# Cross attention in pairs of heads: key map applied to the context, 64-row scores side by side, latents in the loop

### Which function is being tuned?

```python
q_hk = (hidden_q @ Wq.T).reshape(b, s, H, K)
q_big = jnp.einsum('bshk,hkq->bshq', q_hk, w_kc_q)
kv_rope = kv_c * cos[None] + _rotate_half(kv_c) * sin[None]
q_r = jnp.einsum('bshq,hqr->bhsr', q_big, W_qr)
k_r = jnp.einsum('bld,hdr->bhlr', kv_rope, W_kr)
scores = jnp.einsum('bhsr,bhlr->bhsl', q_r, k_r)
attn = jax.nn.softmax(scores, axis=-1)
ctx_c = jnp.einsum('bhsl,bld->bhsd', attn, kv_rope)
ctx_lat = jnp.einsum('bhsd,hkd->bshk', ctx_c, w_kc_kv)
out = ctx_lat.reshape(b, s, H * K) @ Wo.T
```

### What does the change do?

The key map is no longer multiplied into the queries. For each pair of heads and each row it is multiplied with the context (`keys`, a bank of 128 rows: 64 of each head), and the scores are taken from 64 rows of each, the two heads in turn into two banks. VectorE copies the scores out of the banks and takes the maxima of the chunks; one exponential covers 2048 positions. The latents are formed in the loop, a head at a time, 128 queries wide. The splits of the context's rows move from POOL (low part) and from DVE (a half of the high part) to DVE and ACT. The order in a pair:

```diff
 query_projection:
-                        mm = product(pe, q_bank[:, :], fold_hi[:, c, :], fold_lo[:, c, :],
+                        mm = product(pe, q_bank[p % 2][:, :], fold_hi[:, c, :], fold_lo[:, c, :],
-                    absorbed(p)
-                    key_map(p)
-                    result(p)
 cross_attention, PE:
+                def keys(g, u, c, row):
+                    if type(g) is not int or 4 * g + c > 0:
+                        pe.wait_ge(kr_lo_ready, 4 * g + c)
+                    for d in range(CT):
+                        mm = product(pe, k_bank[:, :], wkr_hi[u][:, d, :], wkr_lo[u][:, d, :],
                                      kt_hi[:, d, cols], kt_lo[:, d, cols], d == 0, d == CT - 1)
+                def scores(g, u, c):
+                    pe.wait_ge(kr_lo_ready, 4 * g + c + 1)
+                    pe.wait_ge(scores_out, 4 * g + c)
+                    for k, m, first, last in ((qs_hi, kr_hi, True, False), (qs_hi, kr_lo, False, False),
+                                              (qs_lo, kr_hi, False, True)):
+                        for i in range(2):
+                            rows = slice(i * R, (i + 1) * R)
+                            mm = pe.matmul(s_bank[i][:, :], k[u][rows, :], m[c % 2][rows, :],
+                                           start=first, stop=last)
+                def step(g, b, p, u, kind):
+                    turn(g, 0, 0)
+                    turn(g, 0, 1)
+                    keys(g + 1, v, 0, None)
+                    turn_out(g - 1, 1)
+                    turn(g, 0, 2)
+                    latent(g - 1, 1, v)
+                    turn(g, 0, 3)
+                    for c in range(LQ):
+                        mix(g, 0, c, row)
+                        turn(g, 1, c)
+                        scores(g + 1, v, c)
+                        if c < LQ - 1:
+                            keys(g + 1, v, c + 1, None)
+                    mix(g, 1, 0)
+                    turn_out(g, 0)
+                    mix(g, 1, 1)
+                    mix(g, 1, 2)
+                    latent(g, 0, u)
+                    mix(g, 1, 3)
 ACT, from the loop over c on:
+                    for c in range(LQ):
+                        hi_chunk(g, 1, c)
+                        if c < LQ - 1:
+                            keys_hi(g + 1, c + 1)
+                    normalised(g, 0, u)
+                    if b >= 2:
+                        scale_tile(g, 1)
+                    exponentials(g + 1, 0)
+                    out_copied(g, 0)
+                    exponentials(g + 1, 1)
+                    latent_out(g, 0, b, p)
+                    stage(g + 2, *pair_ahead(b, p, 2), u)
+                    if kind == "row_end":
+                        for q in range(LQ):
+                            rows_hi(b + 1, q)
+                    normalised(g, 1, u)
 DVE, likewise:
+                def scores_kept(g, c):
+                    for i in range(2):
+                        ins = dve.tensor_scalar(probs[i][:, c * W:(c + 1) * W], s_bank[i][:, :], 1.0, None,
+                                                ALU.mult, ALU.max, accum_out=cmax[i][:, c:c + 1])
+                    for c in range(LQ):
+                        lo_chunk(g, 1, c)
+                        scores_kept(g + 1, c)
+                        if c < LQ - 1:
+                            keys_lo(g + 1, c + 1)
+                        if b < 2 and c in (0, 2):
+                            largest(g, c // 2)
+                        if b >= 2 and c < 3:
+                            rounding(g, 0, c)
+                    maxima(g + 1)
+                    ...
 middle:
-                latents.tensor(pe)
-                pe.wait_ge(latents.ready, H)
```

More of the change, by code:

```diff
@@ L493, in _, with cross_attention @@
                 turn.vector(dve, 1)
-                key_map(0)
-                queries_out(0)
                 mix_out(1)
-                result(0)
                 fold_out(1)
[L499 to L509, removed]
+                for p in range(1, NP - 1):
+                    mix_out(p + 1)
+                    fold_out(p + 1)
+def cross_attention(nc, mem, rope, q_lat, lat, ctx_dram, wkr_dram, wkv_dram, ffn_dram, w_max, w_scale, w_inv,
+                    ffn8_dram):
+    NP = H // 2
+    NS = B * NP
     with ExitStack() as own:
@@ L521, in cross_attention @@
         kn = sb("kn", [P, LT, 2 * DC], F32R)
-        probs = sb("probs", [P, L])
+        probs = two("probs", [P, L])
         pt_hi, pt_lo = sb("pt_hi", [P, LT, S], F32R), sb("pt_lo", [P, LT, S], F32R)
[L524 to L527, removed]
+        wkr = sb("wkr", [P, CT, 2 * R])
@@ new lines, in cross_attention @@
+        wkr_hi, wkr_lo = two("wkr_hi", [P, CT, 2 * R], F32R), two("wkr_lo", [P, CT, 2 * R], F32R)
+        kr_hi, kr_lo = two("kr_hi", [P, W], F32R), two("kr_lo", [P, W], F32R)
+        qs_hi, qs_lo = two("qs_hi", [P, S], F32R), two("qs_lo", [P, S], F32R)
+        wkv = two("wkv", [P, 2, CT, K])
+        mixed, turned_out = two("mixed", [P, DC]), sb("turned_out", [P, CT, S])
+        cmax, neg_max, total = two("cmax", [P, LQ]), two("neg_max", [P, 1]), two("total", [P, 1])
+        inv = [two(f"inv{i}_", [P, 1]) for i in range(2)]
@@ L552, in steps, with pair_ahead, ahead_exists @@
         def steps(engine, step):
[L553 to L569, removed]
-            for b in range(B):
-                with engine.Fori(0, H // 2 - 1) as k:
-                    step(H * b + 2 * k + 1, b, 2 * k + 1, 1, "inside")
-                    step(H * b + 2 * k + 2, b, 2 * k + 2, 0, "inside")
-                if b < B - 1:
-                    step(H * b + H - 1, b, H - 1, 1, "row_end")
-                    step(H * b + H, b + 1, 0, 0, "row_start")
-            step(H * B - 1, B - 1, H - 1, 1, "end")
-        def query_rows(b, h):
-            return q_abs[:, :, bass.ds(h, 1), bass.ds(b * S, S)].rearrange("p c one s -> p c (one s)")
+            for b in range(B):
+                step(NP * b, b, 0, 0, "row_start" if b else "start")
+                with engine.Fori(0, 2) as k:
+                    step(NP * b + 2 * k + 1, b, 2 * k + 1, 1, "inside")
+                    step(NP * b + 2 * k + 2, b, 2 * k + 2, 0, "inside")
+                for p in (5, 6):
+                    step(NP * b + p, b, p, p % 2, "inside")
+                step(NP * b + 7, b, 7, 1, "row_end" if b < B - 1 else "end")
+        def pair_ahead(b, p, n):
+            return (b, p + n) if type(p) is not int or p + n < NP else (b + 1, p + n - NP)
+        def ahead_exists(g, n):
+            return type(g) is not int or g + n < NS
         def chunk(c):
-            return c // LQ, slice((c % LQ) * W, (c % LQ + 1) * W)
+            return c % CT, c // CT, slice(c // CT * W, (c // CT + 1) * W)
         with nc.Block() as block:
@@ L604, in store @@
-                def store(t):
-                    sp.wait_ge(rounded_ready, t + 1)
-                    sp.dma_start(ffn8_dram[t, :, :], rounded[:, :].bitcast(F32)).then_inc(stored, 16)
-                latents.sync_first(sp)
-                for n in range(2):
-                    sp.dma_start(w_tile[n][:, :], ffn_dram[n, :, :]).then_inc(w_in[n], 16)
-                next_row(0)
-                with sp.Fori(0, H) as n:
-                    for u in range(2):
-                        after_seen(n, u, 2 * n + u + 2)
@@ L615, in _, with load_keys @@
[L615 to L627 removed]
+                def load_keys(g, p):
+                    sp.dma_start(wkr[:, :, :], wkr_dram[p, :, :, :]).then_inc(wkr_in, 16)
@@ new lines, in load_values, with load_tile @@
+                def load_values(g, p, u):
+                    sp.dma_start(wkv[u][:, :, :, :], wkv_dram[p, :, :, :, :]).then_inc(wkv_in[u], 16)
+                def load_tile(tile, u):
+                    sp.dma_start(w_tile[u][:, :], ffn_dram[tile, :, :]).then_inc(w_in[u], 16)
+                def step(g, b, p, u, kind):
+                    if ahead_exists(g, 2):
+                        sp.wait_ge(wkr_lo_ready, g + 2)
+                        load_keys(g + 2, pair_ahead(b, p, 2)[1])
+                    if ahead_exists(g, 1):
+                        if kind != "start":
+                            sp.wait_ge(lat_summed, 2 * g)
+                        load_values(g + 1, pair_ahead(b, p, 1)[1], 1 - u)
+                    if b < 2:
+                        for j in range(4):
+                            sp.wait_ge(w_seen, 4 * g + j + 1)
+                            if type(g) is int and 4 * g + j + 2 >= 2 * FT:
+                                load_tile(j - 2, j % 2)
+                            else:
+                                load_tile(4 * g + j + 2, j % 2)
+                    else:
+                        for j in range(2):
+                            t = 2 * g - 2 * 2 * NP + j
+                            if type(t) is not int or t + 2 < FT:
+                                sp.wait_ge(scaled_ready, 2 * t + 2)
+                                load_tile(t + 2, j)
```

(271 more changed lines are left out.)

434 lines of the change are left out of this document (94 added, 340 removed).

### Where does the old version spend its time?

One profiled execution on the slowest core, in us unless ns is written; L12 is line 12 of the kernel. 1 busy time (PEld: TensorE's weight loads), 2 busy tenths in 40 slices (PEclk: granted clock), 3 DMA queues, 4 the chain that ended last, 5 costly groups with the idle time before them and its releaser, 6 DMA issues. The chain is left out here.

```text
span 1721.1 us, 27267 instructions
## 1 busy us (share of the span) xinstructions
PE 1630.8 (95%) x9450; PEld 1357.6 (79%) x9450; DVE 1096.0 (64%) x1587; ACT 817.2 (47%) x1618; POOL 359.3 (21%) x182
## 2 busy tenths in 40 slices
PE   7998999998999989999899998999999999997988
PEld 6887999988989878888799995788778888785433
DVE  5236666656666687666776661447776666647887
ACT  2224444453444555656556563334555555433353
POOL 0506200026000171000200001453344444340000
PEclk9999999999999999999999999999999999998999
DMA  9514222222222131111111111433435444221543
GB/s 348 196 46 135 80 86 77 73 91 91 82 79 73 49 116 55 61 55 49 51 59 61 55 43 61 160 128 116 165 146 200 166 153 176 96 88 50 153 117 121
DMA packets 58600, 180.96 MB, mean 105 GB/s; under 512 B 6464, under 2 KB 7616, under 8 KB 57792
## 3 DMA queue, kind: packets, MB, share of 16 engines
q1 hardware_dynamic: 58560, 180.45, 30.7%
HBM read 161.55 MB, written 18.87 MB: 105 GB/s over the span
## 5 line engine op out<-in xcount | busy, mean ns | idle before, releaser
L66 PE MATMUL bank<-xa_kn,xa_pt_hi 128*128 128x256 f32 x1024 | 292.7, 286 | 14.4 <-DVE xa_pt_lo L863 13.4
L67 PE MATMUL bank<-xa_kn,xa_pt_hi 128*128 128x256 f32 x1024 | 291.3, 284 | 0.0
L68 PE MATMUL bank<-xa_kn,xa_pt_lo 128*128 128x256 f32 x1024 | 291.3, 284 | 0.0
L863 DVE TENSOR_TENSOR xa_pt_lo<-bank,xa_pt_hi 128x512 fp32r<-128x512 f32 x256 | 170.7, 688 | 130.1 <-ACT xa_pt_hi L758 130.1
L803 ACT ACTIVATE xa_probs<-bank,xa_neg_max 128x512 f32<-128x512 f32 x256 | 172.8, 688 | 120.4 <-DVE xa_neg_max L877 120.4
L758 ACT CAST xa_pt_hi<-bank 128x512 fp32r<-128x512 f32 x256 | 144.0, 589 | 173.6 <-PE bank L671 173.6
L66 PE MATMUL bank<-xa_kt_hi,xa_qs_hi 128*128 128x512 f32 x512 | 219.5, 429 | 6.9 <-DVE xa_kt_lo L849 3.6
L858 DVE TENSOR_REDUCE xa_cmax<-bank 128x1 f32<-128x512 f32 x256 | 176.3, 691 | 68.8 <-PE bank L68 56.0
L66 PEld LDWEIGHTS bank<-xa_kn,xa_pt_hi 128*128 128x128 f32 x1024 | 198.0, 193 | 19.3 <-DVE xa_pt_lo L863 9.6
L68 PE MATMUL bank<-xa_kt_hi,xa_qs_lo 128*128 128x512 f32 x512 | 202.8, 396 | 0.0
L67 PE MATMUL bank<-xa_kt_lo,xa_qs_hi 128*128 128x512 f32 x512 | 201.9, 394 | 0.0
(11 more groups left out here) (159 smaller groups left out, 3012.1 us busy)
## 6 DMA issues: line engine op xcount, KB each, us to landing
xa_w_tile<-in_ffn SPq DMA_DIRECT2D x96, 512.0 KB, 3.3
sa_w<-in_wqkv SPq DMA_DIRECT2D x48, 512.0 KB, 5.0
sa_f_raw<-in_ffn SPq DMA_DIRECT2D x32, 512.0 KB, 4.0
ml_w<-ffn SPq DMA_DIRECT2D x64, 256.0 KB, 2.7
qp_wlat<-in_wlat SPq DMA_DIRECT2D x16, 576.0 KB, 6.5
qp_wq<-in_wq SPq DMA_DIRECT2D x16, 512.0 KB, 4.3
rope_kv<-in_ctx SPq DMA_DIRECT2D x4, 2048.0 KB, 8.4
ffn<-xa_rounded SPq DMA_DIRECT2D x32, 256.0 KB, 2.0
```

The lines of the kernel that those rows point to most:

```text
L66: pe.matmul(out, w_hi, m_hi, start=first, stop=False)
L67: pe.matmul(out, w_hi, m_lo, start=False, stop=False)
L68: return pe.matmul(out, w_lo, m_hi, start=False, stop=last)
L863: dve.tensor_tensor(pt_lo[:, rows, :], t_bank[c % 2][:, :].rearrange("p (t s) -> p t s", s=S), pt_hi[:, rows, :].bitcast(F32), ALU.subtrac ...
```

### What were the times without the change?

| what | value |
|---|---|
| median of 3 runs | 1726.68 us (1724.24 to 1729.41) |
| profiled execution: its time, its span | 1722.87 us, 1721.1 us |
| granted TensorE clock, mean | 0.984 |
| busy: PE, DVE, ACT, POOL | 1630.8, 1096.0, 817.2, 359.3 us |
| 190 to 440 us (loop): PE, DVE, ACT busy of 250 | 241.9, 160.7, 111.6 us |
| 690 to 940 us (loop): PE, DVE, ACT busy of 250 | 241.4, 175.9, 149.1 us |
| first matmul of the loop, last transpose of its results | 136.80, 1049.15 us |

### What did the forecast say?

The prediction took TensorE to set the loop's pace, with most of its saved work given back in waits. Its terms, +8 +7 +3 −12 −25 = −19 from 1726.7, gave 1707.7 us, given as 1707, range 1665 to 1745.

### Faster or slower?

Run time went down by 0.86%.

The kernel takes 1712.22 us (1708.64 to 1712.73, 4 runs); the kernel before took 1725.63 (1724.24 to 1729.41, 4 runs): a ratio of 0.9914, interval 0.9893 to 0.9936. The profiled execution took 1712.38 us, its span is 1710.6 us. The prediction said 1707, range 1665 to 1745.

The account below looks back on a forecast made before the run.

Parts of the forecast that it names:

- 37 gained outside the loop: Outside the loop: 12 us from absorbing falling away, 25 us from latents no longer standing alone.
- 18 lost in it: In the loop: 8 us more over the pairs, 7 at the longer start, 3 at the row changes.
- TensorE's work is then about 24.8 us: Loop, per pair: scores 2.75 us, key products 5.5, latents 0.9; TensorE's work 1.8 us less, 56 us over 32 pairs.
- 1.5 to 2.5 us a pair: TensorE's loop waits: 1.5 us a pair in the first two rows, 2.5 in the last two; about 26.8 a pair.
- forecast 85% busy: VectorE in the loop gets four more splits of 0.69 us a pair and is some 85% busy.
- Some 8 us of that come back: Behind the loop: of the latents' 33 us alone, 8 return through loading and splitting output weights; 25 us gained.
- 12 us were forecast: Query projection, outside the loop: absorbing falls away on TensorE's path, 8 × 1.5 = 12 us gained.
- Forecast +10 us for both: Start longer by 7 us (keys, scores, splits chained through one bank); row changes by 3 (VectorE splits context rows).

### Why was the prediction right in its time, and wrong in its terms?

The main cause of the measured outcome: the change gains outside the loop and loses inside it. By the traces, 14.1 us come from the latents, which no longer stand alone behind the loop, and 6.0 from the query projection, which no longer applies the key map; the loop is 8.6 us longer. A pair of heads in it takes 26.90 us as before: 12 slots of TensorE fewer (−2.8; a slot is the 0.23 us from one matmul of 512 columns to the next), switches to 64 rows and back (+1.6), the latents' matmuls and the wait ahead of them (+1.2 by their rows). The start and the row changes are longer.

The forecast was −19 us: 37 gained outside the loop, 18 lost in it. The traces have 20.1 gained outside and 8.6 lost in it. The two errors, 17 and 9.4 us, mostly cancel; that the time came within 5 us of 1707 is luck.

**The pair of heads.** The prediction gave TensorE 24.8 us of work a pair and 2.0 of waiting, 26.8 together. The sum was near (26.90), its parts were not: waits are about 0.35 us a pair, work about 26.5. The step that failed is "TensorE's work is then about 24.8 us": it took the rate of 64-row matmuls inside a run (0.23 us a pair of them) and left out getting there and back. Each of the four score chunks of a pair of heads costs about 0.4 us for that. With the scores over all 128 rows (no switch, every matmul at full price) the kernel took 1741.68 us; with both halves on the same 64 rows (switch and full price) 1793.62; the 51.9 us between them are 128 chunks at 0.41 us. Lying side by side does work: putting both halves on the same rows cost 81.4 us. The net of the 64-row form is the 29.5 us by which the 128-row kernel is slower than the changed one (1712.22).

The Trainium skill, "TensorEngine Tiling (Array Packing)", section "Key Properties", says that a change of the tiling mode drains TensorE, while different tiles can work in parallel. Both agree with the trace: 0.32 us in place of 0.23 on the way out, 0.53 for four transposes in place of 0.36 on the way in, and two matmuls in 0.24 us between.

**The waits.** The prediction had 1.5 to 2.5 us a pair, as the exponentials, staging and scaling stand in a row on ScalarE. The row is as it said (an exponential over 2048 elements took 2.0 us), but TensorE had 1.7 us more to do than thought and covered it. VectorE, forecast 85% busy, was busy 71% (190 to 440 us) and 74% (690 to 940 us). The chain is near, though: with the latents' matmuls left out a pair became 1.04 us shorter, and TensorE then waited for the key map's split 27 times, 15.2 us in all (2 times, 2.4 us, in the changed kernel). With that wait taken off, the latents cost about 1.3 us a pair, a little more than their rows say.

**The latents.** Moving them into the loop costs 29.5 us there (the kernel without them took 1682.67 us), against the 34 us of the stage in which they had stood alone. "Some 8 us of that come back" was wrong in size: 20.0 us came back, so that 14.1 are gained, not 25. Under the latents lay more than the loading of weights. VectorE's split of the first source stands in its queue behind a scale for which GpSimd takes a maximum over the partitions, a wait of 17.0 us. With the maximum moved behind the splits, and the scale behind the norm too, the kernel took 1700.47 us, 11.8 less, and TensorE's wait there was 8.6 us, about what the prediction had for loading and splitting the output weights. Moved behind the splits alone, it took 1712.35: the wait turned up again in front of the norm.

So the move of the latents lost time as it was built: 14.1 us gained behind the loop for 29.5 in it. Leaving them behind the loop would give about 1682.67 + 14.1 = 1697 us, an estimate; it was not run. Even with the queues reordered the gain of 14.1 + 11.8 = 25.9 us stays below the 29.5.

**The query projection.** 12 us were forecast, 6.0 came. The gain for each pair was larger than forecast: a pair's turn in this stage fell from 13.45 to 11.74 us, by 1.7 in place of 1.5. Two things at its ends took that back. First, the 32 first products of query weights took 6.93 us in the changed kernel, at half the pace of before (3.68), and so in every variant of it that was run; the first pair's queries started 4.6 us later. The granted clock reads 1.00 there in both kernels. Both begin slowly (their first 24 matmuls took 5.38 us, those of a later pair 2.8 to 2.9), and the changed one stays so until 30 us in place of 19; why is open. Second, after a wait of 1.40 us for a split, the clock fell to 0.50 (1.2 GHz) under the last pair's queries, which took 1.6 us longer than before, where it stayed at 1.00.

**Start and row changes.** Forecast +10 us for both. By the intervals between the scalings of the mixed results the start cost 16.4 us more, and the stretch with the row changes 4.2, while the last pair, which has no next one to score, gave 11.9 back; the forecast did not have this last term. The loop was forecast 18 longer and became 8.6 longer. The clock is a part of the start: up to 160 us TensorE worked some 11.6 us of the loop at 0.50 in the changed kernel, after waits of 4.4 and 3.7 us for the context's splits and the first exponential, and some 6.1 us in the kernel before. Its matmuls of 512 columns start 0.43 us apart there in place of 0.23, so about half of that is lost, some 2.8 of the 16.4 us, an estimate from the stretches of one microsecond.

### What carries over to other kernels?

Price a packed matmul by a stretch that holds its entry and its exit, not by the distance of two in the middle of a run: short runs of 64-row matmuls between full ones pay the switch each time (here three slots of 0.23 us are saved, 0.7 us, for 0.4 us of switching), so fewer, longer runs would pay it less often; that was not run here. Before a stage that ran alone is moved under another, compare what it costs there with what comes back: here 29.5 us against 14.1. When it is taken away, list what every engine's queue had under it, for what was hidden becomes the wait; and move a wait only to where nothing urgent stands behind it in the same queue.

### What did the runs show of the hardware?

- GpSimd's maximum over the partitions is shown with 0.38 us, but GpSimd stands still before it, 5.8 us in the kernel before and 6.5 to 7.8 in the changed kernel and its variants, and in these 6.9 to 7.5 us after it, wherever it was put: some 14 to 15.5 us between two of its other operations. The trace names no cause.
- With the maximum moved behind the splits alone, VectorE's operations on 128x2 values took 2.22 and 2.28 us while GpSimd split the next weights; the one just before GpSimd began took 0.16. The Trainium skill, "SBUF — State Buffer", section "SBUF: two separate sides", describes the port pair that the two engines share as an exclusive lock, held for a whole instruction, for which a VectorE operation contends when it has two inputs in SBUF or runs in a two-port mode. The rows agree for the product of two such inputs (2.22 us), with each small operation as long as about one of GpSimd's three (6.93 / 3 = 2.3 us); for the one with a single input (2.28 us) they do not show which mode it ran in.
